# A graph attention layer on one core: another order for VectorE's pieces inside a step

**Profiler page.** How to read it: one execution, slowest core, us unless ns; L and a number is a source line. 1 busy time by engine, 2 the same in 40 slices (tenths; PEclk the granted TensorE clock), 3 DMA queues, 4 the chain that set the end, 5 groups by cost and what they waited for, 6 DMA issues and landing times. The chain is left out here.

```text
span 5223.8 us, 92056 instructions
## 1 busy us (share of the span) xinstructions
PE 4870.1 (93%) x28995; PEld 3532.0 (68%) x28995; DVE 3883.1 (74%) x6981; ACT 2757.9 (53%) x3939; POOL 3649.5 (70%) x3491
## 2 busy tenths in 40 slices
PE   3589999999999999999999999999999999999975
PEld 2456777777776777777777777777767777777754
DVE  6547777777777777777777777777777777777777
ACT  2455555555555555555555555555555555555511
POOL 2377777777777777777777777777777777777716
PEclk9799999999999999999999999999999999999975
DMA  6666666666666666666666666666666666666625
GB/s 186 188 194 197 203 194 206 199 200 203 197 205 196 204 201 198 204 196 204 199 200 203 199 202 197 202 201 200 203 200 199 195 205 202 202 198 203 198 67 156
DMA packets 889678, 1019.19 MB, mean 195 GB/s; under 512 B 161780, under 2 KB 778008, under 8 KB 888863
## 3 DMA queue, kind: packets, MB, share of 16 engines
q1 hardware_dynamic: 758843, 774.32, 46.2%
q0 software_dynamic: 108784, 223.44, 16.6%
q10 hardware_dynamic: 21556, 15.50, 1.1%
HBM read 863.59 MB, written 152.34 MB: 194 GB/s over the span
## 5 line engine op out<-in xcount | busy, mean ns | idle before, releaser
L1056 POOL DMA_INDIRECT gath<-msg_src,idx x3328 | 3506.5, 1054 | 1271.3 <-issue 1103.6
L1241 ACT ACTIVATE sil<-a_ps,ba 128x512 f32<-128x512 f32 x832 | 572.5, 688 | 1315.7 <-PE a_ps L1355 1308.3
L1360 PEld LDWEIGHTS v_ps<-wv,msgT 128*128 128x128 f32 x6656 | 863.6, 191 | 416.3 <-issue 260.2
L1176 DVE TENSOR_TENSOR msgT<-xT_ps,rads 128x512 f32<-128x512 f32 x832 | 572.6, 688 | 654.0 <-PE xT_ps L1340 650.9
L1355 PE MATMUL a_ps<-msgT,wa 128*128 128x512 f32 x1664 | 931.1, 641 | 116.1 <-DVE msgT L1176 115.8
L1295 PE MATMUL rad_ps<-wval,hot 128*128 128x136 f32 x6656 | 930.1, 284 | 37.9 <-DVE wval L1147 34.6
L1360 PE MATMUL v_ps<-wv,msgT 128*128 128x128 f32 x6656 | 880.9, 275 | 0.0
L1295 PEld LDWEIGHTS rad_ps<-wval,hot 128*128 128x128 f32 x6656 | 847.9, 194 | 43.3 <-DVE wval L1147 38.4
L1190 DVE SCALAR_TENSOR_TENSOR sil<-a_ps,sil 128x512 f32<-128x512 f32 x832 | 568.0, 683 | 190.7 <-ACT sil L1241 182.4
L1284 PE MATMUL xT_ps<-hotT,win 128*128 128x256 f32 x3328 | 643.1, 315 | 0.0
L1123 DVE SCALAR_TENSOR_TENSOR rads<-rad_ps,b,rows_bc 128x1024 f32<-128x1024 f32 x416 | 532.4, 1280 | 127.7 <-PE rad_ps L1273 127.2
(11 more groups left out here) (234 smaller groups left out, 4496.9 us busy)
## 6 DMA issues: line engine op xcount, KB each, us to landing
rows_bc<-edge_rows SPq DMA_DIRECT2D x416, 768.0 KB
win<-msg_dst SPq DMA_DIRECT2D x1664, 128.0 KB
sums<-run SPq DMA_DIRECT2D x416, 272.0 KB
attr<-in_edge_attr_t SPq DMA_DIRECT2D x1664, 32.0 KB
gath<-msg_src,idx POOLq DMA_INDIRECT x3328
msg_dst<-dst_parts SPq DMA_DIRECT2D x98, 128.0 KB, 2.1
pen_g<-pen_rows SPq DMA_DIRECT2D x208, 32.1 KB
mask_g<-mask_rows SPq DMA_DIRECT2D x208, 32.0 KB
```

The lines of the kernel that those rows point to most:

```text
L1056: pool.indirect_dma_start(gath[:, u, s], None, msg_src, bass.IndirectOffsetOnAxis(ap=idx[:, j // 8, at:at + 1], axis=0)).then_inc(s_gath[u ...
L1176: dve.tensor_tensor(msgT[:, j % 2], xT_ps[:, :], rads[:, j % 4], ALU.mult).then_inc(s_msg, 1)
L1241: act.activation(sil[:, j % 8], a_ps[:, :], ACT.Silu, bias=ba[:, :]).then_inc(s_sil, 1)
L1360: last = pe.matmul(v_ps[:, s * P:(s + 1) * P], lhsT=msgT[:, q, s * P:(s + 1) * P], rhs=wv[:, :], start=True, stop=True)
```

**Starting point.**

| | us |
|---|---|
| time before, median of 3 runs (5225.09 to 5227.14) | 5225.42 |
| the profiled execution's own time | 5225.56 |
| its span | 5223.8 |
| TensorE (PE) busy | 4870.1 (93%) |
| VectorE (DVE) busy | 3883.1 (74%) |
| GpSimd (POOL) busy | 3649.5 (70%) |
| ScalarE (ACT) busy | 2757.9 (53%) |
| one scan over 128x512 in steps 2 and 3 (L1072, L1074), mean | 1.22 |
| one scan in steps 9 and 10 (L1102, L1105), mean | 1.28 |
| the maximum of both scans (L1081), mean | 0.69 |
| the one-hots of a pair (L1133), mean | 1.22 |
| the scaled radial output of a pair (L1123), mean | 1.28 |

**Task.**

```python
h = jnp.maximum(_layernorm(x, axis=-1), 0.0)
msg_src = h @ w_src + b_src
msg_dst = h @ w_dst
message = msg_src[edge_src] + msg_dst[edge_dst]
rad_w = _radial_mlp(edge_scalars, ...)            # 32 -> 64 -> 64 -> 128, SiLU between
message = message * edge_attr * rad_w
message = message @ w_sep + b_sep
msg_h = message.reshape(n_edges, H, AH + VH)
alpha = _smooth_leaky_relu(msg_h[:, :, :AH])
value = msg_h[:, :, AH:]
score = jnp.einsum('ehk,ahk->eh', alpha, alpha_dot)
att = _segment_softmax(score, edge_dst, n_nodes)[..., None]
out = jax.ops.segment_sum(value * att, edge_dst, num_segments=n_nodes)
return x + (out.reshape(n_nodes, H * VH) @ w_proj + b_proj)
```

**Change tried.** Only VectorE's order changes. In even steps the one-hots of a pair (`mark`) come ahead of the running sums (`accumulate`) instead of behind them. In odd steps the softmax piece comes last, behind the scaled radial output (`scale_rad`), instead of ahead of the alpha arithmetic. The first scan goes from step 2 to step 3, the second scan and the row ends from steps 3 and 4 to step 5, and the maximum of the two scans from step 4 to step 6. The pieces of steps 1, 8, 9, 10, 12 and 14 keep their steps.

```diff
-                    elif j == 2:
+                    elif j == 3:
                         dve.wait_ge(s_soft, k + 1)
                         dve.tensor_tensor_scan(fwd[:, :], pen[:, 0:TE], shifted[:, :], -BIG, ALU.add, ALU.max).then_inc(s_soft, 1)
-                    elif j == 3:
+                    elif j == 5:
                         dve.tensor_tensor_scan(bwd[:, :][:, ::-1], pen[:, 1:TE + 1][:, ::-1], shifted[:, :][:, ::-1], -BIG, ALU.add, ALU.max).then_inc(s_soft, 1)
                         dve.wait_ge(s_soft, k + 2)
                         dve.tensor_scalar(ends[:, 0:G], sel[:, :], fwd[:, TE - 1:TE], None, ALU.mult).then_inc(s_soft, 1)
-                    elif j == 4:
                         dve.wait_ge(s_soft, k + 4)
                         dve.tensor_scalar(ends[:, G:2 * G], sel[:, :], bwd[:, 0:1], None, ALU.mult).then_inc(s_soft, 1)
+                    elif j == 6:
                         dve.wait_ge(s_soft, k + 5)
                         dve.tensor_tensor(fwd[:, :], fwd[:, :], bwd[:, :], ALU.max).then_inc(s_soft, 1)
-                    elif j == 6:
                         dve.wait_ge(s_x1, n + 1)
                         dve.tensor_copy(ends_h[:, :], rad_ps[0:H, 1, X1:X1 + 2 * G]).then_inc(s_soft, 1)
...
+                    if j % 2 == 0 and there(t + 2 - LAG):
+                        mark(*later(g, j, 2 - LAG))
                     if there(t - LAG):
                         accumulate(*later(g, j, -LAG))
-                    if j % 2 == 0:
-                        if there(t + 2 - LAG):
-                            mark(*later(g, j, 2 - LAG))
-                    elif there(t + 1 - LAG):
+                    if j % 2 and there(t + 1 - LAG):
                         weigh(*later(g, j, 1 - LAG))
-                    if group(g - 1) and j != 14:
+                    if group(g - 1) and j % 2 == 0 and j != 14:
                         soft(g - 1, j)
                     if there(t):
                         dve.wait_ge(s_sil, t + 1)
                         dve.scalar_tensor_tensor(sil[:, j % 8], a_ps[:, :], 0.25, sil[:, j % 8], ALU.mult, ALU.add).then_inc(s_al, 1)
                         if j % 2 and there(t + 1):
                             scale_rad(*later(g, j, 1))
+                    if group(g - 1) and j % 2:
+                        soft(g - 1, j)
```

**Effect.** Change in run time: -0.94%.

| | before | after |
|---|---|---|
| time, median of 4 runs, us | 5225.26 | 5176.76 (5173.12 to 5179.1) |
| ratio, 95% interval | | 0.9906 [0.9892, 0.992] |
| span of the profiled execution, us | 5223.8 | 5171.4 |
| loop: first to last a_ps of the last 824 of the 832 tiles, us | 4699.8 | 4653.7 |
| drain: last a_ps to the last running sum, us | 98.0 | 91.7 |

The kernel is 48.5 us faster by the medians, 0.9%. The profiled execution after the change is the fastest of its four, so the two spans differ by more, 52.4 us: 46.2 us of these lie in the loop and 6.3 us in the drain; the last stage is unchanged.

The account below looks back on a forecast made before the run. TensorE was taken to bound the edge loop, waiting for VectorE. Gains of 21 us over 51 groups and some 6 us in the drain gave 5225 - 27 = 5198 us; predicted 5199 us, range 5184 to 5214.

Parts of the forecast that it names:

- what bounds the loop: Edge loop: TensorE bounds it and still waits there for VectorE, 115.8 us before the matmul into a_ps, for msgT.
- the drain: End of the edge loop: one-hots run while TensorE aggregates, 0.3 to 0.6 us for each of 15 pairs, some 6 us.
- step 11: Stall behind step 10's scan and subtraction: one-hots ahead of the running sums cut it from 1.38 to about 1.1 us.
- the net gain per group: Each group of 16 steps: 0.57 + 0.3 - 0.45 = 0.42 us gained, times 51 groups 21 us.
- step 3: Stall behind step 2's forward scan: 0.57 us should vanish as the 1.22 us scan moves behind step 3's scaled radial output.
- step 7: Step without wait or slack: the 0.69 us maximum moved into step 6 gives a new wait of about 0.45 us.
- step 5: VectorE's 1.54 us idle before the next xT: scan and two 0.2 us selections just overfill it, costing up to 0.1 us.
- The way to slower: Overfull step 5 delays step 6's msgT; steps 6 and 7 stall about 1.1 us each, ending near 5240 us; slower 0.06.

**Why the prediction was right in direction and too small.**

**The main cause of the measured outcome.** The kernel became 48.5 us faster (5225.26 to 5176.76 us) because VectorE starts the one-hots of a pair where it used to wait for TensorE's aggregation: 0.24 us of recorded idle time and 0.09 us of overlap with the instruction ahead. That makes it 0.33 us earlier in every even step, and TensorE gets this back wherever msgT was late behind an even step: at steps 3, 11 and 15. With this reordering alone, and every softmax piece left in its place, the kernel took 5180.38 us. With the softmax moves alone it took 5221.38 us, against 5225.67 us for the kernel before in the same comparison.

**Right: what bounds the loop.** The forecast said that TensorE bounds it and waits only for msgT. The time from one a_ps to the next changed in four steps of a group, all behind even steps in which VectorE's order or load changed, and in no other step by more than 0.01 us.

**Right in the number, in part by luck: the drain.** About 6 us were forecast for the end, 0.3 to 0.6 us for each of 15 pairs, because the one-hots would run beside the aggregation; from the last a_ps to the last running sum it went from 98.0 to 91.7 us. But 1.7 of these 6.3 us lie in the aggregations themselves, the same instructions before and after (54.1 and 52.4 us). Two rows after the change show why their time varies:

```profile
5009.48 4.00 PE L1295 MATMUL rad_ps<-wval,hot 128*128 128x136 f32 x16 [2.11 <-DVE wval L1146]
5043.92 2.12 PE L1295 MATMUL rad_ps<-wval,hot 128*128 128x136 f32 x16 [2.11 <-DVE wval L1146]
```

The granted clock was 0.50 (1.2 GHz) in the first and 1.00 (2.4 GHz) in the second; over the whole drain it was 0.64 before and 0.61 after, against 1.00 in the loop. How much of the aggregations falls on which level differs between the profiled executions: in the last seven pairs they took 23.9 us here and 25.8 us with the reordering alone, which runs these pairs in the same order. So some 4.6 us are left for VectorE's order, about 0.3 us a pair, and they are not even: in the last seven pairs, which have no softmax piece beside them, TensorE's waits for the weighted values fell by only 0.9 us together (15.6 to 14.8). There the one-hots had run beside the pair's second aggregation for most of their time already before the change (in one pair from 5062.94 to 5064.16 us, the two aggregations from 5060.05 to 5063.87).

**Right: step 11.** A fall of the wait from 1.38 to about 1.1 us was forecast, since the step before keeps its scan and subtraction; it fell to 1.05 us, and the step by 0.33 us.

**Wrong: the net gain per group.** This is the step that failed: 0.57 us (step 3) + 0.3 (step 11) - 0.45 (a new wait in step 7) = 0.42 us was forecast, 21 us over 51 groups; measured 0.71 + 0.33 + 0.14 (step 15) - 0.27 = 0.91 us, 46 us. Three terms were mis-sized, mostly because a row's number was taken for the cost.

- Step 3: the idle time before a_ps was 0.57 us, but without the stall the step is 0.71 us shorter (4.43 to 3.72). In a step without a stall the a_ps starts before the recorded end of the matmuls ahead of it (in step 11's predecessor, aggregation from 2660.66 for 1.09 us, next a_ps at 2661.60, 0.15 us before that end). A stall first uses up this overlap, and only what exceeds it is recorded as idle. So each of these stalls costs some 0.14 us more than its bracket. The Trainium skill ("Perfetto Trace Analysis", section Tensor Engine Instruction) says that TensorE's end times are estimated from the size of the instruction; the 0.15 us by which matmuls overlap on one engine in this trace fit that, but do not show it.
- Step 15: for the same reason it was counted as nothing. It had no bracket, but took 3.85 us where 3.71 was enough, and the one-hots first gave back all of the 0.14 us.
- Step 7: a new wait of 0.45 us was forecast for the maximum; the step grew by 0.27 (3.72 to 3.99). The maximum has 0.69 us in its record but costs 0.61 in sequence (from 2640.32 to the next instruction at 2640.93); the reordering gave 0.33 us back; and step 5, which I thought overfull by up to 0.1 us, fitted: its last selection ended 0.02 us before the next msgT began.

The sum of the recorded waits hides this: it fell by 45.3 us (115.8 to 70.5), close to the loop's 46.2 us, but only because what it leaves out cancels, 0.28 us a group won at steps 3 and 15 against 0.27 us lost at step 7.

**Not worked out in the forecast: which part pays.** The forecast put its largest term, step 3, down to the scan that leaves step 2, although by its own terms the moves alone would not have paid (0.57 us won, 0.69 and up to 0.1 us lost). They are worth next to nothing by themselves: with the moves alone, 0.72 us won at step 3 were lost again at step 7 (0.67 us), since the maximum then falls on a step without slack. The reordering by itself already took 0.33 of step 3's 0.71 us, and it is what halves the price of the maximum. The whole softmax rearrangement adds some 3.6 us to the reordering by the medians (5180.38 against 5176.76; the single times overlap) and 5.4 us in the loop of the profiled executions, where step 3 gains another 0.38 us and step 7 gives back 0.28.

**The way to slower, not taken.** The fear was that the overfull step 5 would stall steps 6 and 7 by about 1.1 us each. Step 6 kept its 6.92 us and step 7 lost 0.27. It is a matter of place, though: with the piece of step 5 ahead of the scaled radial output, as the odd pieces had been, step 6 took 7.24 us and the kernel 5193.62 us.

**Left open.** Whether VectorE's order has a part in how much of the drain runs at the higher clock: there is one profiled execution of each kernel. And the stall of step 11: 1.05 us of recorded idle with some 0.14 us hidden under it, times 51, would be an estimated 60 us; nothing was run to take it out.

**What to carry to other kernels.**

On an engine that works in order, put work that waits for nothing ahead of work that waits for another engine: here a 1.22 us instruction moved ahead of a 0.24 us wait won 45 us in 5225, without any work removed. Size a stall by the time from start to start of the same instruction in a disturbed and in an undisturbed step, not by the idle time recorded before it. A piece that is moved out of a crowded step pays only if the step that takes it has slack at the very instruction that the other engine waits for; look at both steps, or the wait merely changes its place. And look at the granted clock before a difference of a few microseconds in a stretch is put down to a change of order.

**What the runs showed of the hardware that was not expected.**

- TensorE's recorded idle time left out some 0.14 us of each stall of the loop, and a stall of 0.14 us (step 15) did not appear at all.
- In the drain the granted clock of TensorE changed between 1.00 and 0.50, and the two aggregations of a pair, the same 16 matmuls each time, took 2.12 or 4.00 us. With the softmax moves alone the drain was 3.8 us shorter and its aggregations 3.9 us, although TensorE's waits in it hardly changed (34.6 us for the weighted values before, 33.9 with the moves).
- VectorE's records overlap: an instruction that waits for nothing starts some 0.08 to 0.09 us before the recorded end of the one ahead of it (the one-hots at 2661.46, after msgT from 2660.86 for 0.69 us). One that waits for its own predecessor's result starts about 0.03 us after that end (the second running sum at 2662.98, after the first from 2662.60 for 0.35 us): such a wait costs about 0.11 us here. The Trainium skill ("Perfetto Trace Analysis", section DVE / Act Engine Instruction) has the recorded end at the acknowledged write, while the next instruction may begin its prefetch as soon as the one ahead has finished executing; the overlap in these rows fits that.
